# A third stage as a pipeline over three sample pairs, and keys stacked through scratch memory

### What does this kernel compute?

```python
# second sublayer: windowed attention, keys and queries with rope, 16 heads of 16
scores = jnp.einsum('bhnqd,bhnkd->bhnqk', qb, kband) * math.sqrt(dk)
attn = jax.nn.softmax(jnp.where(valid[None, None], scores, neg), axis=-1)
out = jnp.einsum('bhnqk,bhnkd->bhnqd', attn, vband)
...
# fourth: causal attention of one head
q, k, v = jnp.split(x @ W_qkv, 3, axis=-1)
attn = softmax(where(causal, -inf, q @ k.T / sqrt(256)))
x = layernorm(x + attn @ v)
# fifth: gated mixing; qh is x by heads, kh and vh are the context by heads
g = jnp.concatenate([x, ctx, ctx], -1)
log_fg, ig = log_sigmoid(g @ fgate + fbias), g @ igate + ibias
cs = jnp.cumsum(log_fg)
log_D = where(ltr, cs - cs.T, -inf) + ig.T
max_log_D = log_D.max(-1)
C = (qh @ kh.T / 8) * exp(log_D - max_log_D)
h = (C / (maximum(abs(C.sum(-1)), exp(-max_log_D)) + 1e-6)) @ vh
x = layernorm(x + (h - mean(h)) * rsqrt(var(h) + 1e-5) * outnorm)   # mean, var by head
# sixth: 8 of 32 experts by a router on x, and a shared MLP
```

### What was edited?

In stage 1 the matmuls and copies that stack the keys go; SyncE stores the high and low parts of the keys in scratch memory (8 transfers) and loads them stacked (6 transfers). TensorE waits for these loads before the first scores. The contraction takes 48 rows instead of 64. In stage 3 the loops are written out as ten steps. A step i holds the projection, attention and gates of pair i, the mixing of pair i-1, and the result's turn and the choice of experts of pair i-2, interleaved in a fixed order on each engine. The context, its transpose, the normed activations, their transpose, the cumulated gates and the sources have two buffers; the banks of PSUM are dealt out anew (0 and 1 to the first part, 2 to 7 to the mixing). Two copies out of PSUM (av, hm) move from VectorE to ScalarE.

```diff
-STACKS = BLOCKS
+STACKS = BLOCKS // 2
...
+        def stacked_rows(j):
+            return slice(64 * j, 64 * j + 3 * HD)
...
             def stack(n):
-                high, low, place = ((q_high, q_low, stack_q), (k_high, k_low, stack_k))[n % 2]
-                for part, src in enumerate((high, low)):
+                for part, src in enumerate((q_high, q_low)):
...
                 stack(1)
+                pe.wait_ge(*k1_loaded(it, 16 * 6))
...
                     pe.wait_ge(*a["q"](it, i // 2 + 1))
-                    pe.wait_ge(*a["k"](it, i // 2 + 1))
...
-            if stacking:
-                dve.wait_ge(*a["stacked"](it, 2))
-                dst, src = stack_place(1)
-                dve.tensor_copy(dst, src).then_inc(a["k"].sem, 1)
...
+        def sp_stack_keys(sp, it):
+            for name, src, ready in (("k_high", k_high, "khigh"), ("k_low", k_low, "klow")):
+                sp.wait_ge(*one[ready](it, 1))
+                by_block = parts[name].rearrange("(k b r) t -> b r k t", k=KT, b=4)
+                for b in range(4):
+                    sp.dma_start(by_block[b], src[ROW_GROUP[b]:ROW_GROUP[b] + 2 * HD, :, :].bitcast(F32))\
+                        .then_inc(k1_stored.sem, 16)
+            sp.wait_ge(*k1_stored(it, 16 * 8))
+            sp.wait_ge(*one["o_ps"](it, 1))
+            for m, name in enumerate(("k_high", "k_high", "k_low")):
+                by_head = parts[name].rearrange("(b j e) t -> j e b t", b=BLOCKS, j=2)
+                for j in range(2):
+                    first = 64 * j + HD * m
+                    sp.dma_start(stacked_k[first:first + HD, :, :].bitcast(F32), by_head[j]).then_inc(k1_loaded.sem, 16)
...
             with sp.Fori(0, PAIRS - 1) as it:
+                sp_stack_keys(sp, it)
                 sp.wait_ge(*one["x1b"](it, 1))
...
-        c = sb3("c", [P, TILES, DIM])
+        c3 = [sb3(f"c_{n}", [P, TILES, DIM]) for n in range(2)]
+        cT3 = (cT, sb3("cT_b", [P, KT, TOK]))
+        xn3 = (xn, sb3("xn_b", [P, TILES, DIM]))
+        xnT3 = (xnT, sb3("xnT_b", [P, KT, TOK]))
...
+        cum3 = [sb3(f"cum_{n}", [P, TILES, NH]) for n in range(2)]
+        sourceT3 = [sb3(f"sourceT_{n}", [2 * NH, TOK], F32R) for n in range(2)]
...
             # TensorE, stage 3
-            project(0)
-            with pe.Fori(0, PAIRS - 1) as it:
-                mix(it, False)
-            mix(PAIRS - 1, True)
+            for i in range(PAIRS + 2):
+                ahead, now, behind = i < PAIRS, 1 <= i <= PAIRS, i >= 2
+                if behind:
+                    turn_result(i - 2)
+                if now:
+                    mix_scores(i - 1, 0)
+                if behind:
+                    result_logits(i - 2)
+                if now:
+                    mix_scores(i - 1, 1)
+                if ahead:
+                    project(i, 0)
+                if now:
+                    mix_values(i - 1, 0)
+                if ahead:
+                    project(i, 1)
+                if now:
+                    mix_scores(i - 1, 2)
+                    mix_values(i - 1, 1)
+                if ahead:
+                    project(i, 2)
+                if now:
+                    mix_scores(i - 1, 3)
+                if ahead:
+                    scores(i)
+                if now:
+                    mix_values(i - 1, 2)
+                if ahead:
+                    turn_prob(i)
+                if now:
+                    mix_values(i - 1, 3)
+                if ahead:
+                    attend(i)
+                    context_gates(i)
+                    turn_attended(i)
+                    own_gates(i)
+                    cumulate(i)
+                    turn_source(i)
...
             # VectorE, stage 3
-            mix(0, True)
-            with dve.Fori(1, PAIRS) as it:
-                mix(it, False)
-            choose_experts(PAIRS - 1)
+            for i in range(PAIRS + 2):
+                restart(dve, dve_chain)
+                ahead, now, behind = i < PAIRS, 1 <= i <= PAIRS, i >= 2
+                if now:
+                    mix_max(i - 1, 0)
+                    mix_max(i - 1, 1)
+                    mix_c(i - 1, 0)
+                    mix_c(i - 1, 1)
+                    limits(i - 1, 0)
+                    mix_max(i - 1, 2)
+                    normaliser(i - 1, 0)
+                    mix_max(i - 1, 3)
+                    mix_c(i - 1, 2)
+                if ahead:
+                    score_max(i)
+                if now:
+                    head_var(i - 1, 0)
+                    mix_c(i - 1, 3)
+                    limits(i - 1, 1)
+                    add_mixed(i - 1, 0)
+                if ahead:
+                    add_attended(i)
+                if now:
+                    last_norm(i - 1, 0)
+                    normaliser(i - 1, 1)
+                if ahead:
+                    norm_attended(i)
+                    add_context_gates(i)
+                if now:
+                    head_var(i - 1, 1)
+                if behind:
+                    choose_experts(i - 2)
+                if ahead:
+                    forget_gates(i)
+                if now:
+                    add_mixed(i - 1, 1)
+                if ahead:
+                    log_gates(i)
+                if now:
+                    last_norm(i - 1, 1)
+                if ahead:
+                    sources(i)
```

More of the change, by code:

```diff
@@ L1418, in sp_phase3 @@
             sp_load3t(sp, 0)
[L1419 to L1427, removed]
+            sp_load3x(sp, 0)
+            sp_load3c(sp, 0)
+            for i in range(PAIRS + 2):
+                if i >= 2:
+                    sp.wait_ge(*three["x5T"](i - 2, 1))
+                    sp.dma_start(columns(xsT["x5"], i - 2, TILES), yT[:, :, :]).then_inc(stored3.sem, 16)
+                if i + 1 < PAIRS:
+                    sp.wait_ge(*three["vp"](i, 1))
+                    sp_load3t(sp, i + 1)
+                    sp.wait_ge(*in3(i, 48))
+                    if i >= 1:
+                        sp.wait_ge(*three["h"](i - 1, 4))
+                    sp_load3c(sp, i + 1)
+                    sp.wait_ge(*three["attended"](i, 1))
+                    sp_load3x(sp, i + 1)
+                if i >= 2:
+                    sp.wait_ge(*three["route"](i - 2, 1))
+                    sp.dma_start(rows(route_dram, i - 2, TILES), route[:, :, :]).then_inc(route_stored.sem, 16)
+                if 1 <= i <= PAIRS:
+                    sp.wait_ge(*three["x5"](i - 1, 2))
+                    sp.dma_start(rows(xs["x5"], i - 1, TILES), y[:, :, :]).then_inc(stored3.sem, 16)
@@ L1435, in pe_phase3, with turn_result @@
             pe.wait_ge(*consts_ready(0, 2))
[L1437 to L1443, removed]
+            def turn_result(it):
+                pe.wait_ge(*three["x5"](it, 2))
+                if it + 1 < PAIRS:
+                    pe.wait_ge(*three["sourceT"](it + 1, 1))
+                pe_turn(pe, y, 0).then_inc(three["x5turned"].sem, 1)
@@ L1444, in project, with result_logits @@
+            def result_logits(it):
+                pe.wait_ge(*three["x5T"](it, 1))
                 for t in range(TILES):
                     for ki in range(KT):
[L1446 to L1453, removed]
+                        last = pe.matmul(PS[:, 0, t * EXPERTS1:(t + 1) * EXPERTS1], yT[:, ki, tokens(t)],
+                                         gate1[:, ki, :], start=(ki == 0), stop=(ki == 1))
+                last.then_inc(three["logits"].sem, 1)
@@ new lines, in project @@
+            def project(it, part):
+                if part == 0:
+                    pe.wait_ge(*in3t(it, 16))
+                    if it >= 2:
+                        pe.wait_ge(*three["lexp"](it - 2, 1))
+                    elif it == 1:
+                        pe.wait_ge(*three["sourceT"](0, 1))
+                else:
+                    pe.wait_ge(*three[("q", "k")[part - 1]](it, 1))
+                if part < 2:
+                    for n in range(2):
+                        blk = 2 * part + n
+                        for ki in range(KT):
+                            last = pe.matmul(PS[:, n, :], aw[:, ki, blk * P:(blk + 1) * P], xT[:, ki, :],
+                                             start=(ki == 0), stop=(ki == 1))
+                else:
+                    for t in range(TILES):
+                        for ki in range(KT):
+                            last = pe.matmul(PS[:, t // 2, (t % 2) * DIM:(t % 2 + 1) * DIM], xT[:, ki, tokens(t)],
+                                             aw[:, ki, 2 * DIM:3 * DIM], start=(ki == 0), stop=(ki == 1))
+                last.then_inc(three[("qp", "kp", "vp")[part]].sem, 1)
@@ L1454, in mix, with scores @@
+            def scores(it):
+                pe.wait_ge(*three["v"](it, 1))
                 for t in range(TILES):
                     s, w = t // 2, width(t)
-                    pe.matmul(PS[:, t, 0:w], identity16[:, :], causal_mask[:, t % 2, 0:w], start=True, stop=False)
+                    bank, cols = score_place(t)
```

(167 more changed lines are left out.)

468 lines of the change are left out of this document (218 added, 250 removed).

### What does the profiler show before the change?

The page is one execution under the profiler, slowest core; times in us unless marked ns, Lnnn a source line. Parts: engine busy times, 40 slices in busy tenths (PEclk is TensorE's granted clock), DMA queues, the critical chain, the costliest instruction groups (busy, mean ns, idle before and its releaser), DMA issues.

```text
span 4579.9 us, 66164 instructions
## 1 busy us (share of the span) xinstructions
PE 3762.2 (82%) x23936; PEld 2976.5 (65%) x23936; DVE 2409.2 (53%) x5229; ACT 1394.9 (30%) x2627; POOL 721.6 (16%) x598
## 2 busy tenths in 40 slices
PE   5777777776688988898898677777769999999995
PEld 3555555555466666666676555555558888888884
DVE  4545555553355555555556344444455555555556
ACT  1333332332334334334333122222223333333331
POOL 0000000000111111111111000000013333333332
PEclk8888888888799999998998766666679999999997
DMA  2000000001665766766665100101030000000001
GB/s 77 10 24 24 15 24 24 10 24 63 139 185 161 154 185 165 152 184 168 151 181 136 37 28 28 46 33 33 24 102 14 10 14 10 10 14 10 14 7 37
DMA packets 143668, 312.44 MB, mean 68 GB/s; under 512 B 19514, under 2 KB 65594, under 8 KB 135362
## 3 DMA queue, kind: packets, MB, share of 16 engines
q1 hardware_dynamic: 143554, 310.73, 24.9%
HBM read 247.22 MB, written 63.47 MB: 68 GB/s over the span
## 4 chain that ended last, share of the span: by engine, by line
issue 64%; PE 28%; POOL 5%; DVE 1%; DMA 1%; SPq 1%; ACT 0%; POOLq 0%; DVEq 0%; ACTq 0%
PE PS L1900 16%; PE PS L1911 8%; POOL rstd L459 1%; POOL k_low L1302 1%; POOL xb L1319 1%; POOL xb L1311 1%; POOL q_low L1302 1%; PE PS L1122 1%; PE PS L1133 1%; POOL hvar L1815 1%; POOL xb L934 0%; PE PS L253 0%; PE PS L226 0%; SPq L568 0%; DVE neg_max L395 0%
## 5 line engine op out<-in xcount | busy, mean ns | idle before, releaser
L395 DVE TENSOR_REDUCE neg_max<-PS 128x4 f32<-128x1024 f32 (+1 forms) x384 | 433.2, 1132 | 239.9 <-PE PS L207 237.1
L459 POOL TENSOR_TENSOR rstd<-var_eps,minus_half 128x2 f32<-128x2 f32 (+1 forms) x136 | 103.6, 762 | 2464.5 <-DVE var_eps L448 2464.5
L364 ACT ACTIVATE prob<-PS 128x512 f32<-128x512 f32 (+1 forms) x768 | 389.9, 560 | 305.1 <-PE PS L235 304.0
L1982 DVE SCALAR_TENSOR_TENSOR acc<-PS,route,acc 128x256 f32<-128x256 f32 x1088 | 451.2, 477 | 52.8 <-PE PS L1911 47.8
L2023 POOL TENSOR_TENSOR h_low<-hidden_t,h_high 128x512 fp32r<-128x512 f32 x272 | 351.9, 1294 | 736.6 <-ACT h_high L1948 736.6
L1900 PE MATMUL PS<-x_high,w_high 128*128 128x512 f32 x1088 | 427.8, 393 | 26.4 <-DVEq L2001 26.4
L1900 PE MATMUL PS<-x_low,w_high 128*128 128x512 f32 x1088 | 427.5, 393 | 0.0
L1900 PE MATMUL PS<-x_high,w_low 128*128 128x512 f32 x1088 | 424.1, 390 | 0.0
L1973 DVE TENSOR_TENSOR hidden_t<-silu_g,PS 128x512 f32<-128x512 f32 x272 | 187.2, 688 | 435.4 <-ACT silu_g L1946 435.4
L1946 ACT ACTIVATE silu_g<-PS 128x512 f32<-128x512 f32 x272 | 162.4, 597 | 554.6 <-PE PS L1900 554.6
L1911 PE MATMUL PS<-w_high,h_low 128*128 128x256 f32 x1088 | 307.9, 283 | 0.0
(11 more groups left out here) (320 smaller groups left out, 6999.7 us busy)
## 6 DMA issues: line engine op xcount, KB each, us to landing
w_down<-in_f_down SPq DMA_DIRECT2D x32, 1408.0 KB, 9.5
w_up<-in_f_up SPq DMA_DIRECT2D x32, 1028.0 KB, 10.2
w_qkv<-in_f_qkv SPq DMA_DIRECT2D x32, 898.0 KB, 12.0
w_out<-in_f_out SPq DMA_DIRECT2D x32, 640.0 KB, 13.9
stacked_q<-scratch_q_high SPq DMA_DIRECT2D x64, 256.0 KB, 8.0
stacked_k<-scratch_k_high SPq DMA_DIRECT2D x64, 256.0 KB, 16.1
w_expert<-in_experts SPq DMA_DIRECT2D x34, 384.0 KB, 3.0
cT<-in_ctxT SPq DMA_DIRECT2D x16, 512.0 KB, 4.8
```

The costliest lines, as they stand in the source:

```text
L364: act.activation(prob[:, n % PROBS, :, 0:win], src, ACT.Exp, scale=scale).then_inc(a["exp"].sem, 1)
L395: dve.tensor_reduce(neg_max[:, h:h + 2, :].rearrange("p h q -> p (h q)"), src, AX.X, ALU.max, negate=True).then_inc(a["max"].sem, 1)
L1982: last = dve.scalar_tensor_tensor(out=acc[:, tile, :], in0=PS[:, 4 + 2 * (n % 2) + t // 2, (t % 2) * DIM:(t % 2 + 1) * DIM], scalar=route4 ...
```

### How long did it take before?

| what | value |
|---|---|
| time, median of 3 runs | 4582.36 us (4580.63 to 4583.11) |
| the profiled execution: its time, its span | 4581.73 us, 4579.9 us |
| busy share of the span: PE, DVE, ACT, POOL | 82%, 53%, 30%, 16% |
| granted TensorE clock, mean | 0.87 of full speed |
| instructions | 66164 |
| one turn of stage 3 (one pair), three in a row | 95.57, 95.57, 95.53 us |

### Did it help?

Change in run time: -0.94%.

The changed kernel takes 4539.64 us (median of 4 runs, 4534.67 to 4545.98) beside 4582.73 us before (4 runs, 4580.63 to 4585.53): a ratio of 0.9906 with an interval of 0.9889 to 0.9924, 43 us less where 152 us were forecast.

A forecast was written before the change was run, and what follows sets the result against it. Order, not an engine, was taken to bound stage 3: 511 us of joint steps plus 50 and 70 make 631 instead of 765 us, gaining 134 us; stage 1 gains some 20 us. Predicted 4430 us, range 4360 to 4505.

The forecast's parts named there:

- the first chain: Stage 3: a pair's way from projection to turned gate sources, about 50 us, counted once alone in the sum.
- joint steps: Stage 3: second chain of one pair beside the first chain of the next; seven of 73 us, 511 us.
- serial tail: Stage 3: attention output, norm, gates, cumulated gates, sources; 25 us that can't be hidden, as the next mixing waits.
- 43 us of mixing and 5 us of the other chain: Stage 3 joint step: 43 us of mixing, plus 5 us of projection and scores that don't fit its waits.
- the strongest way to the other side: Stage 3 rival: waits of both chains add, joint steps of 107 us, about 4665 us in all; slower given 0.05.
- From the last mixing to the fourth stage: End of stage 3: last mixing with its norm and turned result, about 70 us.
- The first stage: Stage 1: without key copies and their matmuls before the scores, 2 to 3 us off each of eight pairs, some 20 us.
- The copies of the keys through memory: Stage 1: may start at 358.3 us, wanted at 381.8 us, so expected in time.

### Why the prediction missed

The kernel became faster for the two reasons that were given, in the third stage the mixing of one pair beside the first chain of the next, in the first the keys stacked through memory, but by 43 us and not by 152 us. Main cause of what was gained: the third stage's joint steps (667.0 us of turns became 603.7 us) and a first stage shorter by 29.8 us. Main causes of what was missing: joint steps of 86.2 us on average where 73 us were forecast, above all because their serial tail took 34.4 us in place of 25 us, and 33.5 us lost in the second stage, to which the forecast gave no term.

**The second stage wasn't in the sum.** The diff's few lines that narrow the contraction from 64 to 48 rows stand in a helper that the second stage calls too. A matmul of 48 rows takes no less time than one of 64: four of them took 0.50 us in both kernels at full clock and 0.80 us at half clock. But the granted clock, which falls to half (1.2 GHz) in every turn, came back to 2.4 GHz mostly after 17.1 us and not after 10.2 us; over the stage it was down for 324 us in place of 243 us. The kernel before with this one edit took 4617.13 us in place of 4582.06 us, with its second stage at 1483.3 us (1481.1 us after the whole change, 1447.6 us before). The changed kernel with 64 rows in the second stage took 4511.5 us in place of 4539.64 us. So this step is shown from both sides. The Trainium skill, in "TensorE: Matmul & The Clock Gate", Part 1: The HAM clock gate, says that the clock follows how busy the engine has lately been; by the profile's busy time this trace does not agree, since the clock rose behind 7.47 busy of 10.2 us with 64 rows and stayed down behind 7.85 of 10.2 us with 48. The same page of the Trainium skill says, in its section "Why this matters for your kernels", that a matmul with few contracted rows takes the time of a full one; the times of 0.50 us above agree.

**The joint step: 43 us of mixing and 5 us of the other chain beside it, then 25 us of tail.** A joint step has a front, in which one pair is mixed while the next is projected and scored, and a serial tail of the next pair's attention output, norm, gates, cumulated gates and sources. The overlap itself came true; that the waits of the two chains add up to steps of 107 us, which the prediction named as the strongest way to the other side, did not. But both terms, the front of 48 us and the tail of 25 us, were too small (steps, fronts and tails are cut here at the first matmul with a pair's sources, 0.2 us behind the windows of one step):

- The front, forecast at 48 us, took 49.4 to 54.6 us, 51.9 us on average. The mixing alone had taken 43.56 us before with TensorE busy 33.96 us of it, so it had 9.6 us of waits. The other work that was put there is far more than these waits and 5 us: by the groups of TensorE's instructions in one front of the kernel after, projection 8.5 + 3.7 us, its scores and mask 3.2 + 1.0 us, its turned probabilities 0.8 us, the router's logits 3.6 us. These are groups with their busy time, mean of one, and the idle time before them with what ended it:

```profile
L1530 PE MATMUL PS<-xT,aw 128*128 128x512 f32 x16 | 8.5, 682 | 0.0
L1633 PE MATMUL PS<-cT_b,xnT_b 64*128 64x128 f32 (+1 forms) x32 | 7.1, 457 | 0.1
...
L1653 PE MATMUL PS<-c,CT 128*128 128x64 f32 x48 | 6.2, 279 | 5.3 <-ACT CT L1766 5.3
...
L1535 PE MATMUL PS<-aw,xT 128*128 128x256 f32 x16 | 3.7, 382 | 0.0
L1512 PE MATMUL PS<-gate,yT 128*128 128x32 f32 x16 | 3.6, 402 | 0.0
```

  That is 20.8 us more of busy TensorE. Only 4.3 us of the old waits were filled (5.3 us remain); most of the rest was paid for by the clock, 0.84 in this front where the mixing alone had 0.54, which shortened the mixing's own matmuls (those of c and CT: 279 ns a matmul, 401 ns before). The forecast had the right kind of term and 4 us too little. Part of these 4 us is new waiting inside the mixing: all four heads of an even tile now lie in one bank of PSUM, and the new code has TensorE wait, behind the second head, for its own matmuls. The same eight matmuls, before and then twice in one front after (the first two rows at a granted clock of 0.50, the last at 1.00):

```profile
2822.49 1.23 PE L1516 MATMUL PS<-cT,xnT 64*128 64x128 f32 x8
2889.27 2.49 PE L1633 MATMUL PS<-cT_b,xnT_b 64*128 64x128 f32 x8
2913.05 1.48 PE L1633 MATMUL PS<-cT_b,xnT_b 64*128 64x128 f32 x8
```

  That is 1.26 us at the first place, and at the second 0.25 us more than before at half the clock. No run took this wait away.
- The tail, forecast at 25 us, took 34.4 us on average. It was taken from the kernel before as if only one pair's work stood in it. In the joint step VectorE's fixed order puts the choice of experts of another pair, 8.2 us, between the gates and their logarithm log_f, and TensorE waited 10.03 us for log_f (4.11 us before). This part is shown: with the choice moved into the front the tail fell from 35.0 to 29.1 us, the steps to 82.0 us and the kernel to 4497.45 us, while the fronts stayed much the same (52.4 us on average). The first joint step, which has no choice to make, had a tail of 29.1 us in the changed kernel as it stands. Of the last 4 us the trace shows 1.7 us as a later turn of x (8.1 us behind the end of the attention output, 6.4 us before) and 1.9 us as the turn of another pair's result that stands ahead of the next mixing; no run took these away.

In all, seven steps took 603.7 us where 511 us were forecast.

**The ends of the third stage.** The first chain alone took 45.6 us (forecast 50 us). From the last mixing to the fourth stage 70 us were forecast; it took 102.7 us. The kernel before had taken 89.1 us for the same stretch: from the last logits on, TensorE waits 26.43 us there for the choice and the fourth stage's loads, and the forecast had left that wait out on both sides, setting the old stage at 765 us where it was 802.5 us. The other 13.6 us are new: the choice of the pair before the last one (8.2 us on VectorE, ahead of the last pair's norm; moving it gave back 7.7 us of this stretch), that pair's logits between the last pair's score matmuls (3.4 us on TensorE), and twice the new wait of 1.26 us inside an even tile. The end of the stretch after, in TensorE's timeline:

```profile
3283.58 3.67 PE L1653 MATMUL PS<-c,CT 128*128 128x64 f32 x16 [1.11 <-ACT CT L1766]
3305.55 1.97 PE L419 MATMUL PS<-identity,y 128*128 128x128 f32 x8 [18.30 <-DVE y L447]
3308.70 3.62 PE L1512 MATMUL PS<-gate,yT 128*128 128x32 f32 x16 [1.17 <-ACT yT L426]
3340.30 0.77 PE L2170 MATMUL PS<-x_high,w_high 128*128 128x512 f32 x1 [27.98 <-DVEq L2271]
```

**The first stage was right, and a little small.** 2 to 3 us a pair were forecast, 20 us in all; a pair went from 136.5 to 133.1 us, 1.2 us of it ahead of the first scores and the rest by the turn of the first outputs, and the stage gave 29.8 us. The narrower contraction has no part in this: alone it left the stage at 1137.0 us beside 1136.9 us. The copies of the keys through memory were in time: the loads were issued 16.6 us and more ahead of the first scores (from 352.80 us for the last two, scores at 369.37 us), which waited for ScalarE alone; in this pair they landed 4.1 to 11.4 us after their issue.

The account: 9.8 us more than forecast from the first stage, 33.5 us lost in the second, 83.6 us less than forecast from the third (50.4 for 134): 107 us, against the 109.6 us between 4430 and 4539.64 us. In the third stage the seven joint steps took 92.7 us more than forecast and the stretch behind them 32.7 us more, the first chain 4.4 us less, and the old stage had been 37.5 us longer than it was reckoned.

The two mends, 64 rows in the second stage and the choice in the front, were not run together. The third stage took 7 us more in the kernel with 64 rows in the second stage than in the changed kernel, with the same program there: its seven steps took 610.6 us in place of 603.7 us, two of them with fronts at a granted clock of 0.71. Why the clock fell at other times there is open.

### What carries over to other kernels?

Before the sum, list every caller of each helper that a diff touches, and give each stage a line of its own in the sum, with a zero if nothing changes there. When two chains are laid beside each other, the serial tail that remains has to be read in each engine's new order: work that was harmless in a wait now stands ahead of what the other engine waits for, and moving 8.2 us of it into a front where that engine has room was worth as much as the whole change. Filling an engine's waits is worth only the waits; what exceeds them adds time, unless the granted clock rises with it.

### What did the runs show of the hardware?

In this kernel's second stage the number of contracted rows acts on the granted clock, though not on the time of a matmul at a given clock. With 48 rows in place of 64 in 2048 score matmuls of a stage of 8385, the stage's mean clock fell from 0.92 to 0.89, its time at half clock rose from 243 to 326 us, a turn went from 86.05 to 88.03 us, and 16 rows of zeros brought it back to 86.01 us. In the first stage the same edit alone changed nothing that shows (1137.0 us beside 1136.9 us, clock 0.86 in both). What in the narrower matmuls keeps the clock down was not tested.

The clock also makes the joint steps uneven. Leaving out the first, which has no choice to make, they took 84.3 to 89.6 us in the changed kernel, and 85.4 to 94.2 us in the kernel with 64 rows in the second stage; the shorter ones have fronts at a granted clock of 0.84 or 0.85 and the longest ones at 0.71 to 0.74. With the choice moved they settled at 81.9 to 82.1 us, all with fronts at 0.78. What sets the one or the other was not tested.
